# Decoder layer: feed-forward weight units placed and loaded together, and the first pair's bias and statistics moved into the second pair

### Which function is being tuned?

```python
x = _layernorm(x + attn(x, w_qkv, w_o))            # 32 heads, 8 key heads, causal
x = _layernorm(x + xattn(x, ctx, Wq, bq, Wk, bk))  # softmax(Q K^T / 32) @ ctx
e = jnp.linalg.norm(x, axis=-1)
y_l = jnp.einsum('bsi,oi->bso', x, dequant_kbit(qweight, lut4, 4))
y_h = jnp.einsum('bsi,oi->bso', x, dequant_kbit(qweight, lut8, 8))
y = jnp.where((e > 64.0)[..., None], y_h, y_l) + bias
x = _layernorm(x + y)
```

### Which lines change?

All seven weight units are loaded right behind the last keys, in a new memory layout: units B11, B21, T2 and T1 have both parts in the first area, the source places of T3, B22 and T4 follow them, and their high parts take the place further on; the sums and the statistics move behind the ring. ScalarE makes the high parts of T2 and T1 in halves inside the last cross-attention group, and those of T3, B22 and T4 behind all parts of the first pair. GpSimd no longer adds the bias of tiles 0 and 1 ahead of the first pair's sums: it adds them when the pair's products are complete, tile 0 between the low parts of the second pair, tile 1 after them. The statistics of tiles 0 and 1 on VectorE move into two places of the second pair, and their normalisation on ScalarE to the third.

```diff
@@ memory layout of the last stage @@
-        for i in range(3):
+        for i in range(4):
             f_low_place(i)
             f_high_place(i)
+        for i in (4, 5, 6):
+            f_low_place(i)
...
-        for i in (3, 4):
-            f_low_place(i)
+        for i in (4, 5, 6):
             f_high_place(i)
...
                                    F_T4: (t_scr, False, True)}[i]
             rows, cols = slice(0, D // 2) if top_rows else slice(D // 2, D), slice(0, BANK) if left else slice(BANK, D)
             return scr[rows, cols].rearrange("(k p) o -> p k o", p=P)
+
+        BIAS_TURN = {n: at for at, n in enumerate((2, 3, 0, 1) + tuple(range(4, TILES)))}
 
         def x2_slot(n):
 
...
             def stage4_last(g):
                 sp.wait_ge(acc_done, use_of(g, key_use(KT - 1)) + 1)
                 sp.wait_ge(f_stored, 16 * BATCH + 32 * GROUPS)
-                load_f(F_B11)
-                load_f(F_B21)
+                for i in (F_B11, F_B21, F_T2, F_T1):
+                    load_f(i)
                 for n in range(2):
                     load_x2(n)
-                load_f(F_T2)
+                for i in (F_T3, F_B22, F_T4):
+                    load_f(i)
                 sp.wait_ge(cu_free, GT * GROUPS + 1)
                 sp.dma_start(bias_bc[:, :], bias.rearrange("(a n) -> a n", a=1).to_broadcast([P, D])).then_inc(bias_ld, 16)
                 store_x2(g, 0)
-                sp.wait_ge(s2_done, GT * GROUPS)
-                load_f(F_T1)
                 sp.wait_ge(x2_stored[0], 16 * GROUPS)
                 load_x2(2)
-                load_f(F_T3)
                 store_x2(g, 1)
-                load_f(F_B22)
                 sp.wait_ge(x2_stored[1], 16 * GROUPS)
                 load_x2(3)
-                sp.wait_ge(acc_done, LAST_ACC + 1)
-                load_f(F_T4)
                 for t in range(2, GT):
                     store_x2(g, t)
                 for t in range(2, GT):
...
                     act.wait_ge(ctx_ld, 16 * GT * (g + 1))
                 copy(cx_hi[:, t, :], cx_in[:, t, :]).then_inc(cx_hi_ready, 1)
 
-            def f_unit_high(i):
+            def f_unit_high(i, halves=(0, 1)):
 
                 act.wait_ge(f_ld[i % 3], 16 * (i // 3 + 2))
-                for h in range(2):
+                for h in halves:
                     copy(f_hi[i][:, 2 * h:2 * h + 2, :], f_in[i][:, 2 * h:2 * h + 2, :]).then_inc(f_hi_ready, 1)
 
             def part_high(q, i):
...
                 ahead(4, 5, 6, 7)
                 exponent2(g, 2)
                 x1_high(g, 3)
+                if last:
+                    f_unit_high(F_T2, (0,))
                 probs_out2(g, 2)
                 normalise2(g, 0)
                 if last:
-                    f_unit_high(F_T2)
+                    f_unit_high(F_T2, (1,))
+                    f_unit_high(F_T1, (0,))
                 exponent2(g, 3)
                 if last:
                     normalise2(g, 1)
+                    f_unit_high(F_T1, (1,))
                     probs_out2(g, 3)
                     return
                 probs_out2(g, 3)
...
             part_high(0, A11)
             part_high(0, A12)
             a21_out(0)
-            act.wait_ge(s2_done, GT * GROUPS)
-            f_unit_high(F_T1)
             for i in (S2, S1, S3, S4):
                 part_high(0, i)
             part_high(0, A22)
+            act.wait_ge(acc_done, LAST_ACC + 1)
             f_unit_high(F_T3)
-            act.wait_ge(acc_done, LAST_ACC + 1)
             f_unit_high(F_B22)
+            f_unit_high(F_T4)
             part_high(1, A11)
             part_high(1, A12)
-            f_unit_high(F_T4)
             normalise2(GROUPS - 1, 2)
             a21_out(1)
             normalise2(GROUPS - 1, 3)
...
                     part_high(q, A11)
                     part_high(q, A12)
                     a21_out(q)
-                for i in (S2, S1, S3, S4):
+                for i in (S2, S1):
                     part_high(q, i)
-                normalise3(2 * q - 2)
+                if q == 2:
+                    normalise3(0)
+                    normalise3(1)
+                for i in (S3, S4):
+                    part_high(q, i)
+                if q > 1:
+                    normalise3(2 * q - 2)
                 part_high(q, A22)
-                normalise3(2 * q - 1)
+                if q > 1:
+                    normalise3(2 * q - 1)
             for n in (TILES - 2, TILES - 1):
                 normalise3(n)
 
...
 
             def row_stats(q, j):
 
+                seen = 6 * q + 3 + 2 * j - (1 if q == 0 and j == 0 else 0)
                 wait(dve, y3_ready, 2 * q + j - 1)
-                wait_alone(dve, y3_stats, 6 * q + 3 + 2 * j)
+                wait_alone(dve, y3_stats, seen)
                 nc.vector.bn_aggr(mv3[:, j, 0:2], st3[:, j, :, :].rearrange("p h s -> p (h s)")).then_inc(y3_stats, 1)
-                dve.wait_ge(y3_stats, 6 * q + 4 + 2 * j)
+                dve.wait_ge(y3_stats, seen + 1)
                 nc.vector.tensor_scalar_add(rv3[:, j, 0:1], mv3[:, j, 1:2], EPS).then_inc(y3_var, 1)
 
             part_low(0, A11)
...
                 u = U_BANK[q % 2]
                 if q == 0:
                     stats_last(GROUPS - 1, GT - 1)
-                dve.wait_ge(x2b_ready, 2 * q + 1)
+                if q:
+                    dve.wait_ge(x2b_ready, BIAS_TURN[2 * q] + 1)
                 add_part(q, U1_OUT, A11, u, 0, 0)
 
                 dve.wait_ge(y3_part, PARTS * q + U1_OUT)
                 add_part(q, C11_OUT, A12, P2_BANK, 0, 0)
-                half_stats(q, C11_OUT, 0, 0)
+                if q > 1:
+                    half_stats(q, C11_OUT, 0, 0)
                 part_low(q, A22)
                 if q == 0:
                     f_unit_low(F_T3)
+                if q == 1:
+                    dve.wait_ge(x2b_ready, BIAS_TURN[0] + 1)
+                    half_stats(0, C11_OUT, 0, 0)
+                    half_stats(0, C12_OUT, 0, 1)
+                    row_stats(0, 0)
                 add_part(q, U2_OUT, S2, u, 0, 1)
                 if 0 < q < TWOS - 1:
                     part_low(q + 1, A11)
                     part_low(q + 1, A12)
+                if q == 1:
+                    dve.wait_ge(x2b_ready, BIAS_TURN[1] + 1)
+                    half_stats(0, U3_OUT, 1, 1)
+                    half_stats(0, C21_OUT, 1, 0)
+                    row_stats(0, 1)
                 if q == 0:
                     f_unit_low(F_B22)
 
-                dve.wait_ge(x2b_ready, 2 * q + 2)
+                if q:
+                    dve.wait_ge(x2b_ready, BIAS_TURN[2 * q + 1] + 1)
                 add_part(q, P5_OUT, S1, P5_BANK, 1, 1)
                 if q == 0:
                     f_unit_low(F_T4)
                 if 0 < q < TWOS - 1:
                     sums(q + 1)
+                if q == 1:
+                    half_stats(1, C11_OUT, 0, 0)
 
                 dve.wait_ge(y3_part, PARTS * q + P5_OUT)
                 add_part(q, U3_OUT, S3, u, 1, 1)
...
                     part_low(1, A11)
                     part_low(1, A12)
                     sums(1)
-                half_stats(q, U3_OUT, 1, 1)
+                if q:
+                    half_stats(q, U3_OUT, 1, 1)
 
                 add_part(q, C12_OUT, S4, P5_BANK, 0, 1)
-                half_stats(q, C12_OUT, 0, 1)
-                row_stats(q, 0)
+                if q:
+                    half_stats(q, C12_OUT, 0, 1)
+                    row_stats(q, 0)
 
                 add_part(q, C21_OUT, A22, u, 1, 0)
-                half_stats(q, C21_OUT, 1, 0)
-                row_stats(q, 1)
+                if q:
+                    half_stats(q, C21_OUT, 1, 0)
+                    row_stats(q, 1)
 
 
         @block.gpsimd
...
 
             def add_bias(n):
 
+                if n < 2:
+                    pool.wait_ge(y3_part, (C12_OUT, C21_OUT)[n])
                 pool.wait_ge(x2ps_ready, 2 * n + 2)
                 nc.gpsimd.tensor_tensor(x2_slot(n)[:, :], x2_slot(n)[:, :], bias_bc[:, :], ALU.add).then_inc(x2b_ready, 1)
 
...
 
 
             pool.wait_ge(bias_ld, 16)
-            add_bias(0)
-            f_unit_low(F_T1, (0,))
+            f_unit_low(F_T1)
             sum_low(0, S2)
-            f_unit_low(F_T1, (1,))
             sum_low(0, S1)
-            add_bias(1)
             sum_low(0, S3)
             rstd2(GROUPS - 1, GT - 1)
             sum_low(0, S4)
             for q in range(TWOS):
-                if q:
+                if q == 1:
+                    add_bias(1)
+                if q > 1:
                     rstd3(2 * q - 1)
                 if q + 1 < TWOS:
                     add_bias(2 * q + 2)
                     add_bias(2 * q + 3)
-                    for i in (S2, S1, S3):
+                    sum_low(q + 1, S2)
+                    if q == 1:
+                        rstd3(0)
+                        rstd3(1)
+                    for i in (S1, S3):
                         sum_low(q + 1, i)
```

(25 more changed lines are left out.)

### What does the profiler show before the change?

How to read it: one execution, slowest core, us unless ns; L and a number is a source line. 1 busy time by engine, 2 the same in 40 slices (tenths; PEclk the granted TensorE clock), 3 DMA queues, 4 the chain that set the end, 5 groups by cost and what they waited for, 6 DMA issues and landing times.

```text
span 1252.2 us, 23604 instructions
## 1 busy us (share of the span) xinstructions
PE 1223.8 (98%) x8134; PEld 1039.8 (83%) x8134; DVE 860.5 (69%) x2486; ACT 580.7 (46%) x1659; POOL 615.8 (49%) x520
## 2 busy tenths in 40 slices
PE   8999999999999999999999999999999999899997
PEld 6888889998788888888877887888888888788886
DVE  7999989565878888788776974353453625866564
ACT  5131213546778877877860222342342524632322
POOL 3522112358766776766750000454456454975552
PEclk9999999999999999999999999999999999999999
DMA  8254435364765445435533113327142454633221
GB/s 288 70 199 137 158 120 203 120 187 135 224 186 153 131 119 152 136 108 149 148 117 109 52 37 120 133 68 269 68 166 103 145 192 152 218 138 114 89 80 68
DMA packets 130870, 174.12 MB, mean 139 GB/s; under 512 B 36672, under 2 KB 91968, under 8 KB 130112
## 3 DMA queue, kind: packets, MB, share of 16 engines
q1 hardware_dynamic: 130752, 172.62, 42.9%
HBM read 115.94 MB, written 56.62 MB: 138 GB/s over the span
## 4 chain that ended last, share of the span: by engine, by line
PE 85%; DVE 6%; POOL 2%; DMA 2%; SPq 2%; ACT 1%; issue 1%; POOLq 0%; DVEq 0%; ACTq 0%
PE bank L994 13%; PE bank L801 12%; PE bank L803 12%; PE bank L802 12%; PE bank L929 6%; PE bank L887 5%; PE bank L914 4%; PE bank L1234 4%; PE bank L1236 4%; PE bank L1235 4%; PE bank L959 2%; PE bank L852 2%; DMA vv<-v_scr 1%; PE bank L810 1%; PE bank L963 1%
## 5 line engine op out<-in xcount | busy, mean ns | idle before, releaser
L2210 POOL TENSOR_TENSOR prob<-prob,rinv 128x512 f32<-128x512 f32 x192 | 206.9, 1079 | 144.3 <-DVE rinv L1789 143.6
L1356 ACT ACTIVATE prob<-bank,nmax 128x256 f32<-128x256 f32 (+1 forms) x512 | 212.0, 430 | 73.6 <-DVE nmax L1781 72.7
L1781 DVE CUSTOM_DVE_ANT_0 bank<-bank,mask 128x256 f32<-128x256 f32 (+1 forms) x512 | 170.3, 384 | 39.0 <-issue 30.0
L929 PE MATMUL bank<-ident,prob 128*128 128x128 f32 x768 | 115.4, 273 | 1.2 <-ACT probT L1286 0.6
L929 PEld LDWEIGHTS bank<-ident,prob 128*128 128x128 f32 x768 | 94.7, 141 | 25.0 <-POOL prob L2210 2.6
L1356 ACT ACTIVATION_READ_ACCUMULATOR prob<-bank,nmax 128x1 f32 x512 | 109.7, 214 | 0.0
L994 PE MATMUL bank<-wo_hi,att_hi 128*128 128x512 f32 x256 | 104.7, 409 | 4.7 <-issue 4.7
L1942 DVE SCALAR_TENSOR_TENSOR k_lo<-bank,bA,k_hi 128x512 fp32r<-128x512 f32 x32 | 24.0, 751 | 120.6 <-ACT k_hi L1489 119.2
L914 PE MATMUL bank<-k,q 96*128 96x256 f32 (+1 forms) x512 | 103.7, 304 | 1.9 <-DMA vv<-v_scr 1.9
L994 PE MATMUL bank<-wo_hi,att_lo 128*128 128x512 f32 x256 | 101.6, 397 | 0.0
L801 PE MATMUL bank<-xc_hi,w_hi 128*128 128x512 f32 x240 | 94.8, 395 | 6.9 <-DVE xc_lo L1644 6.8
(11 more groups left out here) (222 smaller groups left out, 3295.5 us busy)
## 6 DMA issues: line engine op xcount, KB each, us to landing
q<-qk_scr SPq DMA_DIRECT2D x192, 128.0 KB, 2.9
x_st<-x_scr SPq DMA_DIRECT2D x32, 512.0 KB, 4.0
qk_scr<-rot SPq DMA_DIRECT2D x60, 256.0 KB, 2.6
xc_in<-x_cols SPq DMA_DIRECT2D x32, 256.0 KB, 4.8
y<-x SPq DMA_DIRECT2D x16, 512.0 KB, 4.4
x_scr<-y SPq DMA_DIRECT2D x16, 512.0 KB, 3.0
cx_in<-ctx_in SPq DMA_DIRECT2D x16, 512.0 KB, 5.1
x_scr<-x_st SPq DMA_DIRECT2D x16, 512.0 KB, 2.9
```

Of the source, the lines that this page charges most:

```text
L929: mm = nc.tensor.transpose(tb[:, at * P:(at + 1) * P], prob[:, k % 4, c:c + P], ident[:, :])
L1356: mm = nc.scalar.activation(prob[:, k % 4, i * keys:(i + 1) * keys], SBANK[pos][:, i * keys:(i + 1) * keys], ACT.Exp, bias=nmax[:, k % 4, ...
L1781: mm = nc.vector.tensor_tensor_reduce(part, part, mask[:, 2 * P - keys:2 * P], 1.0, BIGGEST, ALU.add, ALU.min, nmax[:, k % 4, i:i + 1])
L2210: nc.gpsimd.tensor_tensor(pr, pr, rinv[:, k % 4, 0:n].unsqueeze(2).to_broadcast([P, n, keys]), ALU.mult)\
```

### How fast was the old version?

| what | before |
|---|---|
| median of 3 runs | 1255.69 us (1254.0 to 1256.18) |
| profiled execution | 1253.97 us, span 1252.2 us |
| TensorE (PE) busy | 1223.8 us, 98% |
| VectorE (DVE) busy | 860.5 us, 69% |
| GpSimd (POOL) busy | 615.8 us, 49% |
| ScalarE (ACT) busy | 580.7 us, 46% |
| granted TensorE clock, mean | 0.996 |

### Faster or slower?

Change in run time: -0.44%.

| what | before | after |
|---|---|---|
| median of 6 runs each | 1255.93 us (1254.0 to 1257.96) | 1249.49 us (1248.42 to 1250.81) |
| profiled execution | 1253.97 us, span 1252.2 us | 1249.76 us, span 1248.0 us |
| TensorE (PE) busy | 1223.8 us | 1223.1 us |
| VectorE (DVE) busy | 860.5 us | 858.5 us |
| GpSimd (POOL) busy | 615.8 us | 615.8 us |

The changed kernel is faster: the ratio of the times is 0.9956, with a 95% interval of 0.9944 to 0.9968. That is 5.5 us (0.0044 x 1255.93), with 4.0 to 7.0 us as the interval; the two medians are 6.4 us apart, inside that interval. No engine has less to do; what changed is when it is done.

The account below looks back on a forecast made before the run. The prediction took TensorE to set the time where the change acts. It summed 5.5 - 1.0 - 0.5 = 4.0 us off, giving 1251.7 us, range 1250.0 to 1255.0.

Parts of the forecast that it names:

- The gap and its price: First pair, third sum's product on TensorE: 3.7 us wait plus about nine slower products, 1.8 us; all 5.5 us go.
- VectorE coming next: First pair: VectorE's additions behind the low parts of B22 and T4 come late for TensorE; 1.0 us given back.
- The statistics: Second pair: the first pair's statistics put about 3.6 us more on VectorE, before additions with slack; cost nothing.
- The late store and load: Tile 0's store moves some 10 us later, tile 6's load behind it to about 1118.5; 0.5 us allowed.
- The way to a slower kernel that the prediction feared: Third pair: tile 0's normalisation waits, load lands 4 us late, TensorE waits and slows: 1257 us; slower given 0.10.

### Why was the prediction right, and where it missed?

**The cause.** The kernel became faster because GpSimd no longer adds the bias of the first two tiles ahead of the low parts of the first pair's sums. Before, TensorE stood still for 3.7 us until the third sum's low part came, and then ran some nine products, most of them at 0.43 us instead of 0.23. With the bias additions put back alone the kernel took 1254.44 us, level with the kernel before (ratio 1.0001, 0.9991 to 1.0012); with the bias additions and the statistics moved and everything else as before it took 1249.49 us (ratio 0.9959), as the whole change does (0.9956). In the first of these two runs the statistics stayed moved and gave nothing, so the gain hangs on the bias additions; what the moved statistics add once the bias is moved was not measured alone.

**The gap and its price, as forecast.** The prediction put the gap at 3.7 us and the slower products behind it at 1.8 us, 5.5 us in all, and said that both would go. They did: in this stage TensorE has no wait on GpSimd left, and its granted clock from 1091 to 1095 us is 1.00 instead of 0.59. The traces have twelve products in those 4 us before and nineteen after. From the first turn to the turn of tile 4, which stands in the second pair, it is 36.46 us before (1069.60 to 1106.06) and 30.85 after (1070.50 to 1101.35), 5.6 us less.

**What was missed: VectorE coming next.** The prediction gave back 1.0 us. It took VectorE's low part of unit B22 to begin at 1085.65 us and to need 3.88 us again, now with GpSimd's additions for later tiles beside it, so that the addition behind it would come late for the fourth sum's product, and likewise the one behind T4's low part. The low part of B22 took 2.30 us. In the timeline after, the low parts of units T3 and B22 on VectorE and the additions behind them are these:

```profile
1082.02 2.88 DVE L1648 TENSOR_TENSOR f_lo<-f_in,f_hi 128x2048 fp32r<-128x2048 f32 x1
1084.83 0.68 DVE L2101 TENSOR_TENSOR x_st<-bank,x_st 128x512 f32<-128x512 f32 x1
1085.43 2.30 DVE L1648 TENSOR_TENSOR f_lo<-f_in,f_hi 128x2048 fp32r<-128x2048 f32 x1
1087.95 0.69 DVE L2101 TENSOR_TENSOR x_st<-bank,x_st 128x512 f32<-128x512 f32 x1 [0.22 <-PE bank L1231]
```

The traces show GpSimd and VectorE taking turns on these operations, each waiting for the whole of the other's. Before the change, VectorE's B22 operation was issued at 1085.65, while GpSimd's bias addition ran until 1087.4. It ended at 1089.5, 2.2 us later, and only then did GpSimd's third low part do its 1.25 us and end at 1090.66. Those two operations of GpSimd, in the timeline before:

```profile
1082.92 4.46 POOL L2313 TENSOR_TENSOR x_st<-x_st,bias_bc 128x1024 f32<-128x1024 f32 x1
1087.34 3.32 POOL L2318 TENSOR_TENSOR x2T_lo<-x_sum,x2T_hi 128x512 fp32r<-128x512 f32 x1
```

The bias addition's 4.46 us hold some 2 us of waiting as well, for VectorE's low part of T3, which ended at 1085.1; such an addition takes 2.4 us elsewhere.

After, it is GpSimd that stands behind: its operation on one number per partition, recorded from 1085.41, takes 2.37 us and ends at 1087.78, just after VectorE's at 1087.73; the same operation takes 0.27 us elsewhere. The bias additions of tiles 2 and 3, from 1089.00, therefore came behind the B22 operation, not beside it. With the B22 operation left out of the kernel before, the other half is seen: the low part on GpSimd fell from 3.28 us to 1.27. The Trainium skill, page "SBUF — State Buffer", section "SBUF: two separate sides", says that the port pair which VectorE and GpSimd share is an exclusive lock that the first comer holds for its whole instruction, and that a VectorE operation with two inputs in SBUF takes it too against a GpSimd operation that reads SBUF. The rows above agree, except that of the two operations recorded 0.02 us apart, at 1085.41 and 1085.43, they cannot tell which came first. VectorE's additions with one input in PSUM took 0.67 to 0.69 us throughout.

The B22 operation also began 1.1 us earlier, counted from the first turn (14.9 us behind it instead of 16.1). The 0.69 us of statistics ahead of it were gone, and the low part of T3 took 2.88 us instead of 3.27. The prediction kept the old start.

So in the first pair nothing was given back: the addition that frees the fourth sum's product was done at 1088.64, against a forecast of 1090.1. With the 0.9 us by which the trace after runs late, that is 2.4 us earlier than forecast, and TensorE had no wait there. The low part of T4 began at 1088.56, ahead of GpSimd's addition at 1089.00, and took 2.63 us. This order was not a given: in the kernel with the bias additions and the statistics moved and the loads as before, it began at 1088.36, behind GpSimd's addition from 1088.13, took 4.33 us, and TensorE waited 0.7 us for what came behind it.

**The statistics.** They were forecast to cost nothing in the second pair, as they stand before additions with slack. In this stage of the changed kernel TensorE has no wait on VectorE.

**The late store and load.** The prediction allowed 0.5 us for the load of tile 6, which has to wait until tile 0 is stored. In the chain after the change:

```profile
1114.35 1.25 ACT x_st L1620
1115.62 3.60 DMA out<-x_st
1119.24 3.27 DMA x_st<-x_scr
1122.65 1.06 PE bank L805 x8
```

The load was issued at 1119.24, or 1118.3 without the 0.9 us by which this trace runs late, against a forecast of 1118.5, and the wait is 0.3 us; the eight turns behind it took 1.06 us instead of 0.87, so 0.5 us in all. The way to a slower kernel that the prediction feared, a load 4 us late, did not come.

**The sum.** The prediction said 5.5 - 1.0 - 0.5 = 4.0 us off and 1251.7 us. With the VectorE term at nothing the same sum is 5.5 - 0 - 0.5 = 5.0 us, beside 5.1 us measured between the two traces in this stage and 5.5 us (4.0 to 7.0) by the timed runs. Direction, place and mechanism of the gain were right; the step that failed is the 1.0 us given back by VectorE, of which nothing was. The median, 1249.49 us, lies 0.5 us under the lower bound of 1250.0. The ratio of 0.9956, applied to the median of 1255.69 us from which the prediction counted, gives 1250.2 us, at the very edge of the range. Of the 1.5 us between the forecast gain of 4.0 us and the measured 5.5 us, 1.0 us is the VectorE term; the other 0.5 us is within the noise of the timed runs.

**What the rest of the change was worth.** Without the early loads and the new places of the weight units TensorE waits 0.7 us in the first pair for an addition behind the late unit T4 and another 0.5 us for a tile. The stage then took 171.64 us in the profiled execution, against 170.16 with the whole change and 175.26 before, but the timed kernel took 1249.49 us all the same. So this part is worth some 1.5 us by the two traces and nothing that the timed runs can show, and only once the bias additions are moved: with them put back, the early loads left the kernel level with the one before.

### What carries over to other kernels?

When the busiest engine has one gap, follow the engine that ended it back through its queue: work that nobody needs soon, standing ahead of work that is awaited, can be moved. Here that gave back the whole gap of 3.7 us and more, because the products behind it had run at the lower clock too. Where GpSimd and VectorE both run large operations on SBUF, read the two timelines side by side: in these traces an operation much longer than its like elsewhere was waiting for the other engine, and where two such operations began 0.2 or 0.4 us apart, the later one paid. Of a change in several parts, put one part back and take one part alone before crediting the whole.

### What did the runs show that was not expected?

- GpSimd operations on one number per partition take as long as VectorE's large one beside them: 2.61 us instead of 0.55, and 2.37 us instead of 0.27.
- Two gaps of 1.4 and 1.1 us, with twelve products between them, left TensorE at full clock (products of 0.23 us behind them). One gap of 3.7 us, and a pair of 1.1 and 2.3 us with 24 products and eight turns between them, were each followed by products of 0.43 us. The granted clock over 4 us, first with the bias additions put back and then with the B22 operation left out:

```profile
1091.00:1095.00 4.00, 3.12 (x7) 2.48 (x8) 2.97 (x2) 0.22 (x1) 3.90 (x4) 0.60 0.00 0
```

```profile
1091.00:1095.00 4.00, 2.86 (x13) 2.06 (x12) 3.10 (x6) 1.24 (x1) 3.90 (x4) 1.00 0.49 185
```

So 2.6 us of idle time in two pieces, the longer of 1.4 us, did not lower the clock, while 3.4 us in two pieces, the longer of 2.3 us, and 3.7 us in one piece were each followed by slow products that cost some 1.7 us on top. With VectorE's B22 operation left out TensorE's idle time fell only by 1.1 us, from 3.7 to 2.6, but the kernel gained 2.2 us in the trace of the stage and 3.0 us (1.3 to 4.8) by the timed runs. Why the clock fell in the one case and not in the other is not shown.
